# A gate computed early and kept in DRAM, a square on ScalarE, a residual sum on GpSimd, mixing in two steps, and new scheduler durations

### What does this kernel compute?

```python
mod = (_silu(L0_c) @ L0_wmod).reshape(L0_c.shape[0], 6, 1, -1)
sa, ca, ga, sb, cb, gb = (mod[:, 0], mod[:, 1], mod[:, 2], mod[:, 3], mod[:, 4], mod[:, 5])
ga = (2 * (ga >= 0) - 1) * jnp.maximum(jnp.abs(ga), 0.25)
gb = (2 * (gb >= 0) - 1) * jnp.maximum(jnp.abs(gb), 0.25)
h = _layernorm(x, axis=-1) * (1 + ca) + sa
x = x + ga * _L0_attn_ref(h, ...)        # chunks of 12 queries, 24 keys, relative positions, softcap 50
h = _layernorm(x, axis=-1) * (1 + cb) + sb
x = x + gb * _L0_ffn_ref(h, ...)

# in _L0_ffn_ref, with x the input h
x_prev = jnp.concatenate([jnp.zeros((B, 1, C), x.dtype), x[:, :-1, :]], axis=1)
xr = mu_r * x + (1.0 - mu_r) * x_prev
xk = mu_k * x + (1.0 - mu_k) * x_prev
r = jax.nn.sigmoid(jnp.einsum('btc,dc->btd', xr, W_r))
k_act = jnp.square(jax.nn.relu(jnp.einsum('btc,dc->btd', xk, W_k)))
out = r * jnp.einsum('btc,dc->btd', k_act, W_v)
```

### What does the change do?

- `gb` is computed with key 120, in the second attention block. One row of it is stored to a DRAM tensor `gbd`; later it is read back, spread over 128 partitions, for the load of `wv2`.
- The square of the feed-forward moves from a VectorE multiply to a ScalarE `Square`.
- The last residual sum of each tile moves from VectorE to GpSimd.
- Mixing was eight fused multiply-adds of 384 columns; it is eight scalings by a per-partition scalar, and one addition over all 3,072 columns.
- The scheduler's durations change (matmuls, VectorE, transfers, the reciprocal, the power on GpSimd). They alter no operation, only the order on the engines and the turns on the buffers.

```diff
@@ schedule
-                free[o.eng] = start + 100.0
-                bus = max(bus, start + 300.0) + o.cost
+                free[o.eng] = start + 420.0
+                bus = max(bus, start + 500.0) + o.cost
@@ durations
 def mm_ns(n, count=1):
-    return count * max(57.0, n / 1.95 + 4.0)
+    return count * max(66.0, n / 2.3 + 4.0)
...
 def dve_ns(n, rate=1, count=1):
-    return 70.0 + count * (90.0 + n / (0.96 * rate))
+    return count * (140.0 + n / (0.96 * rate))
...
 def dma_ns(nbytes):
-    return nbytes / 300.0
+    return nbytes / 270.0
@@ build_program
+    gbd = nc.dram_tensor("gbd", [1, HID], F32, kind="Internal").ap()
@@ ln_tile
-        pr.add("POOL", 1500, key, lambda g: g.tensor_tensor(out=mv()[0:rows, 3:4], in0=mv()[0:rows, 2:3],
+        pr.add("POOL", 800, key, lambda g: g.tensor_tensor(out=mv()[0:rows, 3:4], in0=mv()[0:rows, 2:3],
...
-        pr.add("DVE", dve_ns(1024, 2), key, lambda v: v.tensor_scalar(
+        pr.add("DVE", dve_ns(1024, 1.6), key, lambda v: v.tensor_scalar(
@@ attention
-            pr.add("DVE", dve_ns(864), key, lambda v, dn=dn, rc=rc, two=two, flat=flat: v.reciprocal(
+            pr.add("DVE", 5400, key, lambda v, dn=dn, rc=rc, two=two, flat=flat: v.reciprocal(
@@ the loop over the attention blocks
         if b == 1:
             load_w("wr", 110)
+            gb = mod_gate("gb", 5, 120, 0.5)
+            gbv = Val(None)
+            dma(121, 4096, lambda: gbd, lambda: gb()[0:1, :], (al(gb),), (al(gbv),), lane_of(gb, "sg"))
...
     load_w("wk2", 400)
-    gb = mod_gate("gb", 5, 405, 0.5)
+    gb = Val(pXC)
+    dma(405, 524288, lambda: gb()[:], lambda: bass.AP(gbd.tensor, gbd.offset, [[0, 128], [1, 1024]]),
+        (al(gbv),), (al(gb),), lane_of(gb, "ld"))
     load_w("wv2", 410, gb)
@@ the feed-forward
         for dst, mu, kk in ((xk, cMK, -44), (xr, cMR, -43)):
-            def fm(v, dst=dst, mu=mu, d=d, h2=h2, n=n):
+            def fm(v, dst=dst, mu=mu, d=d, n=n):
                 for ct in range(8):
-                    m = v.scalar_tensor_tensor(out=dst()[:, CW * ct:CW * ct + n], in0=d()[:, CW * ct:CW * ct + n],
-                                               scalar=mu()[:, ct:ct + 1], in1=h2()[:, CW * ct:CW * ct + n],
-                                               op0=ALU.mult, op1=ALU.add)
+                    m = v.tensor_scalar(out=dst()[:, CW * ct:CW * ct + n], in0=d()[:, CW * ct:CW * ct + n],
+                                        scalar1=mu()[:, ct:ct + 1], scalar2=None, op0=ALU.mult)
                 return m
-            pr.add("DVE", dve_ns(n, 1, 8), base + kk, fm, keys + [(h2, "p"), al(d), al(mu)], (al(dst),))
+            pr.add("DVE", dve_ns(n, 3, 8), base + kk, fm, [al(d), al(mu)], (al(dst),))
+            pr.add("DVE", dve_ns(8 * n, 2), base + kk, lambda v, dst=dst, h2=h2, n=n: v.tensor_tensor(
+                out=w3(dst, 0, n), in0=w3(dst, 0, n), in1=w3(h2, 0, n), op=ALU.add),
+                keys + [(h2, "p"), al(dst)], (al(dst),))
...
-            pr.add("DVE", dve_ns(n), base + ot, lambda v, rl=rl, ka=ka, ot=ot, n=n: v.tensor_tensor(
-                out=ka()[:, CW * ot:CW * ot + n], in0=rl()[:, 0:n], in1=rl()[:, 0:n], op=ALU.mult),
+            pr.add("ACT", act_ns(n), base + ot, lambda s, rl=rl, ka=ka, ot=ot, n=n: s.activation(
+                out=ka()[:, CW * ot:CW * ot + n], in_=rl()[:, 0:n], func=AF.Square, scale=1.0),
                 (al(rl),), (al(ka),))
...
-            pr.add("DVE", dve_ns(1024), base + 27 + 10 * i, lambda v, th=th, x=xts[t], r=r: v.tensor_tensor(
+            pr.add("POOL", 2000, base + 27 + 10 * i, lambda v, th=th, x=xts[t], r=r: v.tensor_tensor(
                 out=th()[0:r, :], in0=th()[0:r, :], in1=x()[0:r, :], op=ALU.add),
                 ((th, 0), (th, 1), al(xts[t])), ((th, 0), (th, 1)))
```

### Where does the old version spend its time?

One profiled execution on the slowest core, in us unless ns is written; L12 is line 12 of the kernel. 1 busy time (PEld: TensorE's weight loads), 2 busy tenths in 40 slices (PEclk: granted clock), 3 DMA queues, 4 the chain that ended last, 5 costly groups with the idle time before them and its releaser, 6 DMA issues.

```text
span 854.4 us, 9792 instructions; the slowest of 8 cores (824.3 to 854.4 us)
## 1 busy us (share of the span) xinstructions
PE 563.5 (66%) x3248; PEld 290.7 (34%) x3248; DVE 541.8 (63%) x928; ACT 180.8 (21%) x276; POOL 34.0 (4%) x45
## 2 busy tenths in 40 slices
PE   0127794855687766788758855810976859494977
PEld 0124342432243433343434423300433424252543
DVE  4667436799655733742683227879778594949573
ACT  1024561210043202221212422000211112020211
POOL 5100000000000000000000000000100000000000
PEclk9999787776698998798879976865897979798898
DMA  7999999877889245123425940265031211211011
GB/s 206 298 273 273 268 286 153 143 224 197 244 149 227 102 42 73 64 99 28 65 99 199 216 57 15 102 232 165 1 99 50 99 50 50 99 49 54 1 54 49
DMA packets 68802, 110.09 MB, mean 129 GB/s; under 512 B 40896, under 2 KB 41152, under 8 KB 68752
## 3 DMA queue, kind: packets, MB, share of 16 engines
q1 hardware_dynamic: 68752, 109.47, 49.9%
HBM read 90.37 MB, written 19.08 MB: 128 GB/s over the span
## 4 chain that ended last, share of the span: by engine, by line
PE 33%; DVE 26%; DMA 24%; issue 11%; SPq 3%; ACT 1%; DVEq 0%; ACTq 0%
PE PD L830 8%; DVE wk L687 6%; DVE fm L502 6%; PE PD L592 5%; DMA mir<-bds 5%; DMA st<-wmod 4%; PE PD L728 4%; PE PD L847 3%; SPq L342 3%; PE PD L860 3%; DMA shx<-mir 3%; DMA xt<-x_in 3%; DVE fm L820 3%; PE PD L609 3%; DMA xt<-x2d 3%
## 5 line engine op out<-in xcount | busy, mean ns | idle before, releaser
L687 DVE RECIPROCAL wk<-PA 128x864 f32<-128x864 f32 (+1 forms) x20 | 106.3, 5314 | 51.4 <-PE PA L683 51.4
L830 PE MATMUL PD<-fm,wt 128*128 128x384 bf16 (+1 forms) x384 | 68.3, 347 | 56.0 <-DVE fm L820 53.7
L609 PE MATMUL PD<-wt,fm 128*128 128x512 bf16 x320 | 86.2, 432 | 19.8 <-ACT bds L635 18.4
L728 PE MATMUL PD<-wt,av 128*128 128x512 bf16 (+1 forms) x272 | 79.3, 453 | 14.8 <-DVE av L711 12.2
L592 PE MATMUL PD<-fm,wt 128*128 128x420 bf16 (+1 forms) x320 | 67.7, 374 | 21.8 <-DVE fm L597 16.6
L469 ACT CAST wt<-st 128x1024 bf16<-128x1024 f32 x48 | 50.1, 1044 | 89.4 <-DMA st<-wq 51.0
L580 PE MATMUL PD<-fm,wt 128*128 128x408 bf16 (+1 forms) x320 | 66.6, 367 | 3.3 <-DVE xc L735 2.4
L830 PEld LDWEIGHTS PD<-fm,wt 128*128 128x128 bf16 x384 | 39.2, 109 | 85.6 <-issue 69.4
L495 PE MATMUL PT<-c_id,xn 128*128 128x128 bf16 (+1 forms) x272 | 24.3, 242 | 65.2 <-DVE xn L489 37.2
L419 DVE SCALAR_TENSOR_TENSOR xc<-st,c_s,xc 128x1024 f32<-128x1024 f32 x42 | 53.8, 1281 | 20.9 <-DMA st<-wmod 20.0
L847 PE MATMUL PD<-wt,fm 128*128 128x512 bf16 (+1 forms) x272 | 62.7, 381 | 0.0
(11 more groups left out here) (79 smaller groups left out, 668.0 us busy)
## 6 DMA issues: line engine op xcount, KB each, us to landing
st<-wmod SPq DMA_DIRECT2D x48, 512.0 KB, 6.8
xt<-x_in SPq DMA_DIRECT2D x16, 512.0 KB, 8.1
st<-wk SPq DMA_DIRECT2D x16, 512.0 KB, 7.0
st<-wv SPq DMA_DIRECT2D x16, 512.0 KB, 5.2
xc<-x_in SPq DMA_DIRECT2D x16, 512.0 KB, 3.8
x2d<-xc SPq DMA_DIRECT2D x16, 512.0 KB, 2.8
out<-st SPq DMA_DIRECT2D x16, 512.0 KB, 2.9
shx<-mir SPq DMA_DIRECT2D x20, 288.0 KB, 7.8
```

Source lines behind the costliest of these rows:

```text
L609: m = t.matmul(out=ps()[:, 0:512], lhsT=hv()[:, CW * ct + g0:CW * ct + g0 + 128], rhs=W["wv"]()[:, 1024 * ct + 512 * hf:1024 * ct + 512 * ...
L687: pr.add("DVE", dve_ns(864), key, lambda v, dn=dn, rc=rc, two=two, flat=flat: v.reciprocal(out=flat(rc), in_=two(dn)), (al(dn),), (al(rc),))
L728: m = tt.matmul(out=ps()[0:r, 0:512], lhsT=avt[t]()[:, 128 * h:128 * h + r], rhs=W["wpost"]()[:, 1024 * h + 512 * hf:1024 * h + 512 * hf + ...
L830: m = t.matmul(out=ps()[:, 0:n], lhsT=W["wk2"]()[:, 1024 * ct + 128 * ot:1024 * ct + 128 * ot + 128], rhs=xk()[:, CW * ct:CW * ct + n], st ...
```

### How long did it take before?

| | before |
|---|---|
| time, median of 3 runs | 860.06 us (859.91 to 862.41) |
| the profiled execution | 856.4 us, span 854.4 us |
| spans of the 8 cores | 824.3 to 854.4 us |
| TensorE matmuls busy | 563.5 us (66%) |
| VectorE busy | 541.8 us (63%) |
| ScalarE busy | 180.8 us (21%) |
| GpSimd (POOL) busy | 34.0 us (4%) |
| chain that ended last, by engine | PE 33%, DVE 26%, DMA 24%, issue 11% |
| L687 reciprocal of the softmax sums | 20 times, mean 5314 ns |
| L419 pass of a `wmod` piece | 42 times, mean 1281 ns |
| L502 scale and shift out of PSUM, 128 columns | part of 168 of several widths, mean 319 ns |

### Faster or slower?

Change in run time: -4.1%.

| | before | after |
|---|---|---|
| time, median | 860.59 us (859.91 to 862.41, 4 runs) | 827.62 us (820.06 to 835.87, 4 runs) |
| ratio to before | | 0.9585, 95% interval 0.9496 to 0.9674 |
| profiled execution, its span | 856.4 us, 854.4 us | 823.48 us, 821.7 us |
| spans of the 8 cores | 824.3 to 854.4 us | 797.9 to 821.7 us |
| VectorE / ScalarE / GpSimd busy | 541.8 / 180.8 / 34.0 us | 493.0 / 204.2 / 72.8 us |

The medians are over all runs, and the ratios leave out the disturbed ones, which took longer (one of the four after, up to half of a kernel's runs in the experiments), so where the two differ, an effect is taken here as a difference of ratios times 861 us.

A forecast was written before the change was run, and what follows sets the result against it. It saw TensorE waiting for VectorE between attention and feed-forward and after each feed-forward block's last matmul. 860 - 16 (gap) - 15 (blocks) + 2 (slower add) + 7 (early gate) - 4 (durations) = 834 us, range 814 to 851.

The forecast's parts named there:

- Moving the gate empties the stretch between attention and feed-forward, 16 us off: Between attention and feed-forward: moving the second gate's about 15 us of VectorE away leaves weight load, norms and mixing; 16 us off.
- The early gate costs 7 us in the early attention blocks: Early attention blocks: the gate's 15 us of VectorE and 4 MB of loads land there; 7 us charged.
- the strongest way to a slower kernel: Attention: early gate work crowds reciprocals, delays mirrored-bias transfers; reordering costs over 30 us, ending at 868 us; slower given 0.07.
- The new durations bring 4 us: Attention: new durations, above all the reciprocal's 5.4 us, reorder the work; 4 us gain, the most doubtful term.
- The feed-forward blocks become 3 us shorter, 15 us in all: Feed-forward blocks of 47.2 us: VectorE's run after TensorE's last matmul shortens; some 3 us per block, 15 over five.
- mixing, eight scalings and a wide addition in 3.7 us in place of 4.33: Feed-forward mixing: eight scalings at 0.25 us plus a wide add of 1.7 us, 3.7 against 4.33 for eight passes.
- two of the three residual sums stand in the run of VectorE that TensorE waits for: Feed-forward block: of three residual adds of 1.23 us, two stand in VectorE's run that TensorE awaits, and leave it.
- The slower sum on GpSimd costs 2 us: Feed-forward residual add on GpSimd: slower there, it delays an input reload and the last store; 2 us back.
- The delay of an input reload: Feed-forward: the slower add on GpSimd holds up an input reload, counted with the last store's delay as 2 us.
- The square moved to ScalarE is worth little: Feed-forward square, 0.555 us forty times: leaves VectorE while TensorE is busy anyway; worth little, and ScalarE has room.

### Why was the prediction right, and which of its terms were wrong?

The main cause of the gain of 33 us (36 by the ratio 0.9585) is that two parts of the change work together ahead of the feed-forward: the new scheduler durations, which reorder the attention blocks, and the second gate computed early. With the durations alone the ratio to the kernel before was 0.9716 (24 us off), with the early gate alone 0.9976 (no change), and with both and the feed-forward's old operations 0.9418 (50 us off). The three changes of operations in the feed-forward then took back 12 us by its length, 14 by the ratios. The predicted total of 834 us was good by luck, because large errors nearly cancelled: forecast were 3 us more in attention (7 for the gate, less 4), 16 less in the gap behind it and 13 less in the feed-forward (15, less 2); measured were 26 less, 9 less and 5 more (medians of the cores).

- **Moving the gate empties the stretch between attention and feed-forward, 16 us off.** The mechanism was right, the size too large. From the last residual sum of attention to the first product it took 43.4 us before and 34.0 after (median of the cores), 9.4 us less; 12.2 with the gate moved alone. I took the gate's whole 15 us of VectorE for the length of the path. Three of its eight passes already ran ahead of attention's last residual sum, so that about 11.5 us of it lay in the stretch. The stretch also waits for what no one moved: on the chain 6.37 us for a piece of `wv2` and 3.28 us for a tile, and 4.26 us for the gate read back, which is new.
- **The early gate costs 7 us in the early attention blocks.** This held in neither setting. With the old durations attention ended 19 us later (542.5 to 561.3 us), and the gate was worth nothing: 857.7 us, ratio 0.9976. It is the kind of loss that the prediction named as the strongest way to a slower kernel; that the reciprocals and the mirrored-bias transfers were what it crowded is not shown. With the new durations attention ended at 517 to 524 us in the three kernels with the early gate and all of these durations, and at 527 and 535 us in the two with the gate late: no price can be seen. That the price lies in the order into which the gate puts the rest, and not in its own 15 us, is argued from this.
- **The new durations bring 4 us.** This was the term most wrong. Alone they brought 24 us (ratio 0.9716), in the profiled execution 16 us of the start of the feed-forward and 7 us of its length. With the gate early they brought 48 us (0.9976 to 0.9418). I had named the reciprocal's 5.4 us above all. With that duration alone put back in the changed kernel the time was 825.2 us against 827.6, so nothing hung on it there. Putting back the matmul durations gave 839.2 us, the transfer model 833.2, the small VectorE operations 821.2. No group carries the effect by itself. Matmuls are the likeliest single part. That a list scheduler answers to small changes of its input with another order everywhere is argued from this, not shown.
- **The feed-forward blocks become 3 us shorter, 15 us in all.** Wrong in sign: the feed-forward grew from 253.7 to 258.7 us, although VectorE's busy time in a block fell from 34.7 to 25.8 us. Two steps failed.
  - The first is mixing, eight scalings and a wide addition in 3.7 us in place of 4.33. Eight scalings take 1.84 us and the addition 1.75, so that sum (3.6 us) was good. But the scheduler put the eight scalings of `xr` between the scalings of `xk` and the addition of `xk`, so that this path took 5.56 us. By its rule an operation that depends on the one just finished may start 60 ns later, and one that is ready may start at once; the earliest start wins, and the key, which would have put `xk` first, only breaks ties. The fused multiply-add had no such seam. By the same rule the 1.2 us statistics of a later tile slipped in ahead of the scalings. TensorE waited 11.35 us ahead of the first product where it had waited 10.2. With one dependence that puts the addition of `xk` first, the feed-forward took 249.3 us and the kernel 810.8 us.
  - The second is that two of the three residual sums stand in the run of VectorE that TensorE waits for, 2.5 of the 3 us. In the kernel before only one of them stood in TensorE's wait of 10.22 us, and in the better order a later tile's statistics, 1.2 us, stand there instead. So even in that order TensorE's wait was 9.7 us against 10.2 with the old operations and the same durations, and a block 0.6 us shorter. The end of the feed-forward, from the fifth block's first product on, was 5 us longer (67.3 against 62.4). In all, 249.3 us stand against 246.8: the three changes gained nothing even there.
- **The slower sum on GpSimd costs 2 us.** It takes 2.35 us against 1.23. No run had it alone. Two parts of its price are in the traces. The last sum of the kernel stands on the path to the end, where it accounts for 1.1 us. In the small last block a sum stopped one of VectorE's scalings for 2.1 us, which the prediction didn't foresee, in a stretch where TensorE waits for these scalings (7.3 us of wait, where it was 4.1 with the old operations). The delay of an input reload that it named isn't seen: in one block of the kernel after, read closely, VectorE waited 0.20 us for a reload.
- **The square moved to ScalarE is worth little.** Nothing speaks against it: ScalarE's square takes 523 ns, and none of the waits that TensorE had in the block was for it. No run had it alone.

Sum of the measured parts, medians of cores: -25.8 in attention, -9.4 in the gap, +5.0 in the feed-forward, about -30 us; the median span of the cores fell by the same 30 us (839.4 to 809.1), that of the slowest by 33. What stays open is which of the durations matters, and through which order.

### What carries over to other kernels?

Where a program orders the work itself, splitting one operation into two opens a seam, and the scheduler may fill it with work that nobody waits for; look at what stands between the halves, on the path that another engine waits for, before counting the saved time. Measure a moved piece of work under the schedule it will run in: here the same move was worth nothing under one set of durations and 20 us or more under another. Before taking an operation's time off a wait, look in the timeline whether it stands inside that wait, and what will take its place. And when a prediction comes out right, check its terms: here attention was off by 29 us one way and the feed-forward by 18 us the other.

### What did the runs show of the hardware?

Eight cores with the same program and different data drift apart in one part only. In the kernel before, attention ended between 527.2 and 556.9 us, and the feed-forward that followed took 252.9 to 255.0 us on all of them. The views of the DRAM tensor of the mirrored bias, one of core 1 (feed-forward from 571.5 us) and one of core 7 (from 600.1 us), show the small scattered transfers landing later on the slow one:

```profile
DMA to landing us min/median/max: 2.9/7.6/17.8
```

```profile
DMA to landing us min/median/max: 2.6/9.8/17.8
```

ScalarE waited 22.2 us for these transfers on core 1 and 40.0 us on core 7. That the transfers are the cause is likely, and not shown. A gain in the attention part is therefore known from one trace to no better than some 5 us, as an estimate from this scatter, and one in the feed-forward to about 1 us.

A sum on GpSimd can stop a scaling on VectorE for its whole length. In the last block of the kernel after, core 7, the view of the line of the scalings, restricted to this stretch, gives the shortest, median and longest of eight equal instructions in ns, and GpSimd's timeline gives what ran beside them:

```profile
L826 DVE TENSOR_SCALAR fm<-fm,c_muk x8: 245/246/2335, 790.5 to 793.8; 128x144 bf16<-128x144 bf16 x8
```

```profile
790.72 2.39 POOL L877 TENSOR_TENSOR st<-st,xt 128x1024 f32<-128x1024 f32 x1 [6.37 <-DVE st L875]
```

One scaling took 2335 ns instead of 246, as long as the GpSimd sum that started at 790.72 us, and this lay on the path: TensorE stood idle 7.3 us ahead of the last block's first product, where it had been 4.1 us in the kernel with the old feed-forward. The Trainium skill says in "SBUF — State Buffer", section "Who interferes with whom", that VectorE in a mode that uses both of its port pairs contends with GpSimd for the one they share, and that whoever issues first has it for the whole instruction while the other is blocked. The trace agrees, 2.1 us of delay beside a sum of 2.39 us. It happened once on each of the eight cores (2335 to 2342 ns), and again with xk's addition put first. With VectorE's old durations the sum met a scaling of `xr` instead (2344 to 2350 ns), for which the first product doesn't wait: TensorE's wait there was 2.5 us on core 7, and the end of the feed-forward took 62.8 us where it took 67.5. The order differs in other places too, so not all of these 5 us are the block's. The other blocks' scalings average 309 ns.

TensorE's first product after each wait took 11.8 to 13.5 us for the same 64 matmuls, in kernels that waited 9.7, 10.2 and 11.35 us ahead of it; with the durations alone, and with the old feed-forward, in two groups near 12.0 and 13.2 us. At the rate of the products behind it (512 columns in 216 ns) these would be 10.4 us. The granted clock shows why: it was 0.50 (1.2 GHz) at the end of the wait and stayed there when the product began, and the matmuls came at half the rate until it was 1.00 (2.4 GHz). The kernel after, core 7, product from 705.98 us (window, its length, busy us of TensorE with its matmuls, granted clock, DMA share, GB/s):

```profile
700.00:705.90 5.90, 0.00 (x0) 0.50 0.15 62
705.90:708.00 2.10, 2.02 (x7) 0.50 0.03 8
708.00:710.00 2.00, 2.00 (x8) 0.50 0.00 0
710.00:712.00 2.00, 2.00 (x9) 0.63 0.00 0
712.00:714.00 2.00, 2.00 (x14) 1.00 0.00 0
```

That product took 13.24 us. In a product of 12.01 us (old feed-forward, core 7, from 747.82 us) the clock was back at 1.00 already from 752 us on. So each such wait cost 1.4 to 3.1 us more than its own length.
